# Loading W ahead of x and reordering the first three pairs in a routed LoRA kernel

**Profiler page.** One profiled execution on the slowest core, in us unless ns is written; L12 is line 12 of the kernel. 1 busy time (PEld: TensorE's weight loads), 2 busy tenths in 40 slices (PEclk: granted clock), 3 DMA queues, 4 the chain that ended last, 5 costly groups with the idle time before them and its releaser, 6 DMA issues.

```text
span 1538.7 us, 22725 instructions
## 1 busy us (share of the span) xinstructions
PE 1466.4 (95%) x8904; PEld 763.9 (50%) x8904; DVE 684.3 (44%) x1558; ACT 560.7 (36%) x1013; POOL 106.4 (7%) x161
## 2 busy tenths in 40 slices
PE   3388999999999999999999999999999999999999
PEld 2245555555555565555565544444444444444444
DVE  4996668777876787787777410000000000000000
ACT  5575765556654656564655200000000000000000
POOL 0000000112111111111110000000000000000000
PEclk9699999999999999999999999999999999999999
DMA  9036665556555545564463393443443433443330
GB/s 328 35 105 206 231 210 193 184 166 201 169 177 170 194 153 179 179 200 144 159 201 132 106 368 128 127 127 126 125 124 123 124 125 126 127 126 125 124 122 34
DMA packets 89546, 242.47 MB, mean 158 GB/s; under 512 B 10306, under 2 KB 18242, under 8 KB 89186
## 3 DMA queue, kind: packets, MB, share of 16 engines
q1 hardware_dynamic: 79282, 209.50, 40.5%
q0 software_dynamic: 10160, 31.53, 7.0%
HBM read 135.74 MB, written 105.25 MB: 157 GB/s over the span
## 4 chain that ended last, share of the span: by engine, by line
PE 51%; DMA 1%; DVE 1%; ACT 0%; issue 0%; SPq 0%; ACTq 0%; DVEq 0%
PE bank_x L629 16%; PE bank_z L629 13%; PE raw L629 10%; PE bank_y L629 6%; PE ps_ra L565 1%; PE bank_x L583 1%; PE raw L547 1%; PE bank_z L583 1%; PE bank_y L583 1%; DMA out<-out_sb 1%; PE raw L583 1%; DMA w_spill<-wall 0%; DVE x_ring L1198 0%; DVE comb L1280 0%; DVE wall L1396 0%
## 5 line engine op out<-in xcount | busy, mean ns | idle before, releaser
L629 PE MATMUL bank_x<-wall,comb 128*128 128x512 f16 x2304 | 521.8, 381 | 5.1 <-DVE wall L1369 4.4
L629 PEld LDWEIGHTS bank_x<-wall,comb 128*128 128x128 f16 x2304 | 224.0, 98 | 268.0 <-issue 10.2
L629 PE MATMUL bank_z<-wall,comb 128*128 128x512 f16 x1536 | 343.3, 379 | 1.5 <-DVE comb L1296 1.1
L629 PEld LDWEIGHTS bank_z<-wall,comb 128*128 128x128 f16 x1536 | 149.6, 98 | 179.3 <-DVE comb L1296 1.6
L1355 DVE SCALAR_TENSOR_TENSOR out_sb<-bank_z,back,out_sb 128x512 f32<-128x512 f32 x32 | 24.0, 749 | 428.9 <-PE bank_z L583 428.9
L629 PE MATMUL bank_y<-wall,comb 128*128 128x512 f16 x768 | 174.9, 381 | 0.0
L629 PE MATMUL raw<-wall,comb 128*128 128x512 f16 x768 | 171.0, 379 | 2.1 <-ACT out_sb L912 2.1
L629 PEld LDWEIGHTS raw<-wall,comb 128*128 128x128 f16 x768 | 75.1, 98 | 92.9 <-issue 2.6
L629 PEld LDWEIGHTS bank_y<-wall,comb 128*128 128x128 f16 x768 | 73.2, 98 | 85.7 <-issue 1.7
L565 PE MATMUL ps_ra<-ra_parts,comb 128*128 128x136 f16 x1536 | 101.3, 228 | 12.4 <-DVE comb L1280 6.9
L501 POOL DMA_DIRECT2D w_spill<-wall x112 | 75.8, 679 | 510.2 <-DVE wall L1396 504.0
(11 more groups left out here) (166 smaller groups left out, 1272.1 us busy)
## 6 DMA issues: line engine op xcount, KB each, us to landing
x_spill<-comb SPq DMA_DIRECT2D x105, 512.0 KB, 3.9
comb<-x_spill SPq DMA_DIRECT2D x105, 512.0 KB, 3.4
x_ring<-x SPq DMA_DIRECT2D x64, 512.0 KB, 5.4
out<-out_sb SPq DMA_DIRECT2D x111, 256.0 KB, 4.2
w_spill<-wall POOLq DMA_DIRECT2D x112, 128.0 KB, 2.5
wall<-w_spill SPq DMA_DIRECT2D x7, 2048.0 KB, 10.0
wall<-wT SPq DMA_DIRECT2D x8, 1024.0 KB, 14.6
wall<-wT POOLq DMA_DIRECT2D x8, 1024.0 KB, 6.4
```

The costliest lines, as they stand in the source:

```text
L629: mm = nc.tensor.matmul(into[:], left, tile[:, right * NQ:(right + 1) * NQ], start=(opens and k == 0 and part + right == 0), stop=(k == KH ...
```

**Starting point.**

| what | value |
|---|---|
| time, median of 3 runs (lowest to highest) | 1541.46 us (1540.93 to 1544.95) |
| profiled execution, its own time | 1540.63 us |
| profiled execution, span | 1538.7 us |
| TensorE busy | 1466.4 us (95%) |
| VectorE busy | 684.3 us (44%) |
| ScalarE busy | 560.7 us (36%) |
| moved by DMA | 242.47 MB |

**Task.**

```python
# x (32, 128, 2048), condition and language ids (32,), weights (16, 128, 128)
# W (2048, 2048), Wr (8, 2048), A (8, 16, 2048), B (8, 2048, 16), all float32
x = x + einsum('bct,bcd->bdt', x, weights[condition])
base = einsum('btd,od->bto', x, W)
logits = einsum('btd,ed->bte', x, Wr) + 5.0 * one_hot(language_ids)[:, None, :]
topw, topi = top_k(logits, 2)
gates = sum(one_hot(topi) * softmax(topw)[..., None], axis=-2)
h = einsum('btd,erd->bter', x, A)
lora = einsum('bter,bte,eor->bto', h, gates, B)
out = x + base + 2.0 * lora
```

**Patch.** On SyncE's queue A and the eight chunks of W are issued ahead of or among the halves of x(0) and x(1), in the order 0, 2, 1, 3, B, 4, x, 5, x, x, 6, 7, x. On ScalarE and VectorE the scales of A, Wr, B and W are found first, then those of x(0) and x(1). The sums T1, T2, T4 and T3 are made in halves, each waiting for its own chunks, with one semaphore each. The calls of the first three pairs are listed in another order on all engines, spills and stores included. Helpers for pieces made on TensorE (`across`, `low_done`) are added, but `THROUGH` is empty, so none of them is called and `low_done(engine, n)` waits for `w_low_in` of n + 1 as before.

```diff
+        THROUGH = ()
+        def low_done(engine, n):
+            across = sum(1 for m in THROUGH if m <= n)
+            if n + 1 - across:
+                engine.wait_ge(w_low_in, n + 1 - across)
...
 # SyncE
             sp.dma_start(ids[0:1, 0, :], cond.rearrange("(a b) -> a b", a=1)).then_inc(ids_in, 16)
-            load_x(0)
-            sp.wait_ge(ids_in, 16)
+            load_a()
+            load_chunk(0)
+            load_chunk(2)
+            load_chunk(1)
+            load_lang()
+            load_chunk(3)
+            load_b()
+            load_chunk(4)
+            load_half(0, 0)
+            await_ids()
             load_matrix(0)
-            load_x(1)
+            load_chunk(5)
+            load_half(0, 1)
             load_matrix(1)
...
+            load_half(1, 0)
+            load_chunk(6)
+            load_chunk(7)
+            load_half(1, 1)
             load_half(2, 0)
+            load_half(2, 1)
             load_matrix(2)
...
 # TensorE
             pe.wait_ge(consts_made, 3)
-            turn_x(0, 0, 0)
+            turn_w(0, 0, 0)
+            spread_w(0)
+            turn_w(1, 0, 0)
+            spread_w(1)
+            turn_w(2, 0, 0)
+            spread_w(2)
+            turn_x(0, 0, 3)
             spread_x(0)
-            turn_x(1, 0, 0)
-            layer0(0, (0,))
+            layer0(0, range(0, 3))
+            turn_x(1, 0, 3)
             spread_x(1)
-            layer0(0, (1,))
-            turn_w(0, 2, 0)
-            layer0(0, range(2, 4))
-            spread_w(0)
-            layer0(1, (0,))
-            turn_w(1, 2, 0)
-            layer0(1, (1,))
-            spread_w(1)
-            layer0(1, (2,))
+            layer0(0, (3,))
+            layer0(1, range(0, 3))
             route(0)
             layer0(1, (3,))
-            turn_w(2, 2, 0)
-            spread_w(2)
             product(0, 0, M1, {2: lambda: turn_gated(0, 2, 3)})
-            product(0, 0, M2, {1: lambda: route(1)})
-            product(0, 0, M6, {6: lambda: turn_gated(1, 2, 3)})
-            product(0, 0, M5, {4: lambda: turn_x(2, 2, 3), 5: lambda: spread_x(2)})
-            product(0, 0, M7)
+            product(0, 0, M2, {2: lambda: route(1)})
+            product(0, 0, M6)
+            product(0, 0, M5, {1: lambda: turn_gated(1, 2, 3), 5: lambda: turn_x(2, 2, 3)})
+            product(0, 0, M7, {6: lambda: spread_x(2)})
...
-            product(0, 1, M1, {3: lambda: turn_gated(2, 4, 3), 7: lambda: route(3)})
-            product(0, 1, M2, {2: lambda: turn_x(4, 3, 3), 4: lambda: spread_x(4), 6: lambda: turn_gated(3, 5, 3)})
+            product(0, 1, M1)
+            turn_gated(2, 4, 3)
+            product(0, 1, M2, {1: lambda: turn_x(4, 3, 3), 2: lambda: route(3), 4: lambda: spread_x(4), 7: lambda: turn_gated(3, 5, 3)})
...
 # ScalarE
-            bound_x(0)
-            bound_x(1)
+            split_a()
+            bound(0, 0, 0)
+            split_wr()
+            bound(1, 2, 0)
+            bound(2, 1, 0)
+            bound(3, 3, 0)
+            split_b()
+            bound(4, 4, 0)
+            bound(5, 5, 0)
+            bound(6, 6, 0)
+            bound(7, 7, 0)
+            bound_x(0, 8)
+            pieces(0, 5)
+            bound_x(1, 8)
+            pieces(5, 1)
             split_a1(0)
...
 # VectorE
-            def make_t1():
-                for i in range(4):
-                    dve.wait_ge(w_in[i], 16)
-                dve.wait_ge(diagonal_in, 1)
-                nc.vector.tensor_tensor(words(T1), words(T3), words(B11), ALU.subtract).then_inc(t_made, 1)
+            def half_of(j, h):
+                return words(j)[:, 4 * h:4 * h + 4, :]
+
+            def make_t1(h):
+                dve.wait_ge(w_in[CHUNKS.index((B11, h))], 16)
+                dve.wait_ge(w_in[CHUNKS.index((T3, h))], 16)
+                if h == 0:
+                    dve.wait_ge(diagonal_in, 1)
+                nc.vector.tensor_tensor(half_of(T1, h), half_of(T3, h), half_of(B11, h), ALU.subtract
+                                        ).then_inc(t1_made, 1)
...
+            top_a()
+            top_wr()
+            join_w(0, A, 2)
+            add_diagonal(0)
+            scale_a()
+            make_t1(0)
+            low_a()
+            low_wr()
+            make_t1(1)
+            top_b()
+            join_w(1, BT, 1)
+            add_diagonal(4)
+            scale_b()
+            diff_b()
+            make_t2(0)
+            low_b(0)
+            make_t2(1)
+            low_b(1)
+            low_b(2)
+            make_t4(0)
+            make_t4(1)
+            top_w()
+            join_w(2, W0, 1)
+            scale_w()
+            pieces(0, 2)
             top_x(0)
             join_x(0)
...
             scale_x(0)
             plain_x(0)
+            pieces(2, 1)
+            make_t3(0)
+            pieces(3, 2)
             top_x(1)
...
+            pieces(5, 1)
+            make_t3(1)
+            split_a1(0)
+            find_back(0)
+            make_s3(0)
             low_a21(0)
...
             gates(0)
```

More of the change, by code:

```diff
@@ L217, in cond_resid_kernel @@
         diagonal_in = sem("diagonal_in")
-        t_made = sem("t_made")
+        t1_made = sem("t1_made")
+        t2_made = sem("t2_made")
+        t4_made = sem("t4_made")
         t3_made = sem("t3_made")
@@ L226, in cond_resid_kernel @@
         w_low_in = sem("w_low_in")
+        across_made = sem("across_made")
+        across_in = sem("across_in")
+        diag_w_in = sem("diag_w_in")
         next_bound_in = sem("next_bound_in")
@@ new lines, in load_b, with await_ids @@
+            def load_b():
+                sp.dma_start(b_words, bT).then_inc(b_in, 16)
+            def await_ids():
+                sp.wait_ge(ids_in, 16)
+            sp.dma_start(ids[0:1, 0, :], cond.rearrange("(a b) -> a b", a=1)).then_inc(ids_in, 16)
+            load_a()
[8 more added lines that the diff above has]
+            await_ids()
@@ L353, in _ @@
-            sp.dma_start(b_words, bT).then_inc(b_in, 16)
-            for i in range(4, 8):
-                load_chunk(i)
+            load_half(1, 0)
+            load_chunk(6)
+            load_chunk(7)
+            load_half(1, 1)
             load_half(2, 0)
+            load_half(2, 1)
             load_matrix(2)
-            load_half(2, 1)
+            load_half(3, 0)
+            spill(0, A12)
+            load_matrix(3)
+            spill(0, A22)
+            spill(0, S2)
+            load_half(3, 1)
@@ L359, in _ @@
+            spill(0, S3)
             spill(0, S1)
-            spill(0, A22)
+            spill(0, A11)
+            spill(0, S4)
+            load_half(4, 0)
             store11(0, 0)
[L362 to L367, removed]
+            store22(0, 0)
             load_half(4, 1)
-            spill(0, S2)
-            spill(0, S4)
             load_matrix(4)
-            spill(0, S3)
+            load_matrix(5)
@@ L373, in _ @@
+            spill(1, A11)
+            load_half(5, 0)
             spill_gated(0)
-            load_matrix(5)
-            store22(0, 0)
-            load_half(5, 0)
             store21(0, 0)
-            spill(1, A11)
+            load_half(5, 1)
+            spill(1, A12)
             store12(0, 0)
-            load_half(5, 1)
+            spill(1, A22)
+            spill(1, S4)
+            spill(1, S1)
+            load_half(6, 0)
+            load_matrix(6)
+            spill(1, S2)
             spill_gated(1)
-            spill(1, S1)
+            load_half(6, 1)
@@ L383, in _ @@
+            spill(2, A11)
             spill(1, S3)
[L384 to L391, removed]
             store11(0, 1)
+            load_matrix(7)
+            store21(0, 1)
             load_half(7, 0)
             load_half(7, 1)
-            store21(0, 1)
-            load_matrix(7)
-            spill(2, A11)
-            spill(2, S2)
@@ L399, in _ @@
[L399 to L403, removed]
+            spill(2, A22)
+            load_half(8, 0)
+            spill(2, A12)
+            load_half(8, 1)
+            spill(2, S1)
+            store12(0, 1)
+            spill(2, S2)
             store22(0, 1)
             load_matrix(8)
+            spill(3, A12)
             load_matrix(9)
+            spill(2, S3)
             store11(0, 2)
+            load_half(9, 0)
@@ L419, in _ @@
             spill(3, A22)
-            spill(3, A12)
+            spill(3, S3)
+            spill(3, S1)
             for p in range(LATER, NP - 1):
@@ L634, in product, with across, across_free @@
                 mm.then_inc(product_done, 1)
+            def across(n, c, into, before):
+                j, i = divmod(n, 4)
+                pe.wait_ge(diag_w_in, 1)
+                pe.wait_ge(w_high_in, n + 1)
+                if before:
+                    pe.wait_ge(across_in, before)
+                nc.tensor.matmul(into[:], diag_w, words(j)[:, 2 * i + c, :], start=True, stop=False)
+                nc.tensor.matmul(into[:], minus, wall[:, 2 * n + c, 0:NQ], start=False, stop=True
```

(187 more changed lines are left out.)

120 lines of the change are left out of this document (51 added, 69 removed).

**After the run.** New time over old: 0.9971, so close to no change.

The changed kernel takes 1538.27 us (median of 15 executions, 1535.84 to 1542.11), the kernel before 1543.04 us (15 executions, 1539.57 to 1545.58): ratio 0.9971, 95% interval 0.9962 to 0.9981, so 0.3% or 4.8 us faster. The profiled execution of the changed kernel is one of its slower ones (1540.26 us, span 1538.5 us), and that of the kernel before one of its faster ones (1540.63 us, span 1538.7 us), so the two spans are nearly equal.

What follows compares the result with a forecast made beforehand. VectorE's chain was taken to bound the start, and TensorE everything from 200 us to the end. 7 us from the start plus 3 in pair 1, less 1 for new waits, gave 9 us: 1532 us, range 1525 to 1539 us.

Steps and rivals of the forecast that it cites:

- the early chain is VectorE's, and that W first shortens it: At the start, VectorE idles, then is solid from 30 to past 90 us; W's scale ready near 40 instead of 57 us.
- neither VectorE nor ScalarE has much slack there: Before 130 us, little slack on either engine, so some of the gain is lost to new waits.
- M1's gate at 66 us, the second router at 76 us, hence 7 us: Start: gate opens near 66 instead of 71.37 us, second router near 76 instead of 83.09 us; 7 us saved.
- the 6 to 10 us that were named: Start: x's two scale chains, evacuations and splits, with round trips through TensorE, now follow W's scale, taking 6 to 10 us.
- The router's wait in pair 1, 3 us to be saved: Pair 1: route(3) moves behind two blocks of M2, taking most of the 3.50 us wait at 141.39 us; 3 us.
- One us for new waits of the new orders: Some of the gain is lost to new waits of the new orders; 1 us subtracted.
- The clock: Pair 1, around the router's wait at 141.39 us: moving route(3) should perhaps take away the granted clock of 0.83.

**Why the prediction missed.**

**The main cause.** The change is worth 9.8 us in its start and pair 0: with these alone, and the order of before from pair 1 on, the kernel took 1532.5 us (before 1542.3). The new order of pairs 1 and 2 gives 4.1 us of it back: the whole change took 1536.65 us on the same chip, 5.7 us under the kernel before, and 4.8 us under it in the first timing. In the trace of the changed kernel TensorE leads by 4.37 us when pair 0 ends and by 1.15 us when pair 1 ends; between lie a wait of 4.56 us behind a late spill of the gated parts, one of 3.24 us for x(6), whose two halves took 8.7 and 10.9 us to land instead of 4.4 and 5.8 us, and one of 1.82 us for ScalarE's copy of M4. With SyncE's queue alone put back to its old order, the first two are gone and pair 1 ends 5.6 to 6.6 us earlier in the trace; in time that kernel took 1533.95 us (before 1541.45), and its interval overlaps with the whole change's. So the 4.1 us that the new order of pairs 1 and 2 costs are shown by time. That most of them come from the queue's order is what the traces show, and the times do not settle it.

**That the early chain is VectorE's, and that W first shortens it: right.** W's scale was forecast near 40 us and came at 42.85 us, against 56.77 us before. The forecast's words that neither VectorE nor ScalarE has much slack there hold for VectorE (busy 58.06 us from 30 to 90 us before), not for ScalarE (42.42 us).

**M1's gate at 66 us, the second router at 76 us, hence 7 us: over-sized.** They came at 69.23 and 78.45 us, and the lead at the end of pair 0 was 4.37 us. The 26 us left for x's scales, evacuations and splits between W's scale and the gate were right (42.85 to 69.23 us is 26.4 us). Before it was 14.6 us (56.77 to 71.37 us), so the work moved behind W's scale is 11.8 us and not the 6 to 10 us that were named. What came late is W's scale itself, by 2.85 us: A, which opens the chain, was in at 9.21 us, and the last chunk of W at 37.66 us, each with VectorE waiting for it.

**The router's wait in pair 1, 3 us to be saved: the wait went, the time did not.** The 3.50 us wait of the router of batch 3 (its product with A and Wr) no longer exists, as the router now stands two blocks later in the product M2. But M2 reaches that point behind a wait of 4.56 us. A wait is only saved when what TensorE does in its place is not held itself.

**One us for new waits of the new orders: this is the step that failed.** TensorE's waits of over 0.5 us in pair 1 sum to 10.1 us (1.82, 4.56, 0.51 and 3.24 us), where the kernel before had 7.7 us (3.50, 2.10, 1.07 and 1.07 us) and the forecast left 5.7 us (3 us less, 1 us more). These 2.4 us more are most of the 3.2 us by which the lead shrinks there. The other 0.8 us are busy time (62.42 us from the end of pair 0 to that of pair 1, beside 61.66 us before), 0.3 us of it a transpose for batch 4 that the new order puts ahead of the end of pair 1. In time the new order of pairs 1 and 2 costs 4.1 us, where the forecast had 1 us of loss and 3 us of gain. I had looked at which engine has slack and not at the queue: one `load_matrix` put ahead of a small spill made a transfer that ScalarE needs wait 12.8 us for the first layer.

**The clock: right in one place, lost in another.** I had hoped the granted clock of 0.83 around 150 us would rise. It was 0.91 from 140 to 160 us after, but 0.91 from 180 to 200 us, where it was 1.00 before; in this trace the waits of 4.56 and 3.24 us are each followed by a slow stretch. In the changed kernel's trace, in stretches of 4 us (length; busy us of TensorE, its weight loads, VectorE, ScalarE, GpSimd; granted clock; DMA share; GB/s):

```profile
136.00:140.00 4.00, 0.05 (x1) 0.08 (x1) 0.49 (x2) 0.80 (x2) 0.00 (x0) 1.00 1.04 409
140.00:144.00 4.00, 4.00 (x30) 2.96 (x30) 3.96 (x6) 1.94 (x3) 0.75 (x1) 0.57 0.38 103
```

TensorE stood nearly still from 136 to 140 us (busy 0.05 us), and over the next 4 us the granted clock was 0.57, near its lower level of 1.2 GHz. The router of batch 3 took 4.02 us there; the same product for batch 2 took 3.00 us at full clock, at 122.62 us. So the wait of 4.56 us costs about 1 us more in the router alone, and 1.7 us by the whole row (4.00 us busy at 0.57; an estimate). In another execution of the same kernel the wait of 3.02 us for x(6) was followed by a clock of 1.00. With the queue put back the clock is 1.00 in each 20 us from 120 to 200 us, and no wait is over 2.24 us. The Trainium skill, TensorE: Matmul & The Clock Gate, section "What's actually happening", describes these two levels, 1.2 and 2.4 GHz; the trace agrees.

**The time.** 1532 us was forecast and 1538.3 us measured, inside the range of 1525 to 1539 us. The gain was half of the 9 us forecast. The kernel with the start alone does take 1532.5 us, but by another sum: 3.8 us at the end of pair 0 and 3.4 us more in pair 1, where the waits of before shrink by themselves by 2.3 us and 1.1 us go with the clock. The forecast had 3 us in pair 1 from the move of the router, which this kernel lacks, and 7 us from the start, which gave 3.8 us there; so that it meets 1532 us is luck. These 7.2 us are what the two profiled executions differ by (1540.63 less 1533.71 us is 6.9 us); the other 2.9 us of the 9.8 are that the one of before lay 1.7 us under its median and the other 1.2 us over.

**What to carry to other kernels.**

When a start gets earlier, read the queue that feeds the stage behind it as a list of its own: for each small transfer that an engine waits for, ask which wait of the issuing engine stands ahead of it. A large reordering is best timed in two parts, cut where the stages meet; here the part that was meant to follow the gain gave 4 us of it back. And a single profiled execution can hide or invent 4 us of 1540: compare traces at the same piece of work, and times by medians.

**What the runs showed of the hardware.**

How long a transfer takes to land depends on what else is under way. The DMA issues of the changed kernel from 126 to 142 us:

```profile
g_spill<-gated_parts SPq DMA_DIRECT2D x1, 128.0 KB, 9.5
```

This 128 KB spill was issued right behind a 512 KB spill and a 512 KB load, with 1 MB of the next W under way from GpSimd. In the kernel before the same spill, behind a 512 KB spill and with 1 MB of W under way, took 8.9 us; the next one, issued at 161.54 us with neither, landed in 1.7 us. The Trainium skill, DMA: Bandwidth & Descriptors, section "Queues, rings and completion order", says that on each DMA engine descriptors are consumed in ring order. That order alone does not give the 9.5 us: the two transfers ahead took 3.5 and 5.4 us and were in by 134.6 us, the spill at 139.1 us, near the end of GpSimd's 1 MB, which took 10.1 us. Which of the two holds it was not tried. The halves of x(6), 512 KB each, took 4.4 and 5.8 us in the kernel before, 8.7 and 10.9 us in the changed one, and 6.6 and 9.0 us with SyncE's queue alone put back to its old order.

Executions of one kernel differ by more than the changes under study: 12 executions took 1531.08 to 1541.50 us with the spill of the gated parts issued early, and five only 1531.72 to 1533.71 us with the start new and the rest old. The spread goes with the granted clock: of the 15 executions of the changed kernel, the six with a mean clock of 0.996 took 1535.84 to 1538.27 us, the two with 0.992 took 1541.40 and 1542.11 us. The traces show where it can arise. The same wait is followed by a slow stretch in one execution and not in another, as that for x(6) in two executions of the changed kernel (3.24 us, first row; 3.02 us, second row):

```profile
180.00:184.00 4.00, 3.84 (x23) 2.27 (x24) 2.98 (x16) 0.88 (x3) 0.00 (x0) 0.65 0.00 0
180.00:184.00 4.00, 3.22 (x34) 2.21 (x34) 3.32 (x18) 2.35 (x4) 0.00 (x0) 1.00 0.00 0
```

A wait of 2.7 us near 470 us is in every trace: behind it the clock was 0.64 over 4 us in the kernel before, and 1.00 in a kernel with the new start and each sum of W's blocks made by one instruction. What decides it was not tried.
